# Chunks of 24 and 40 tiles in place of 16 and 48, four table stages in place of six, in a graph and mixture-of-experts layer on one core

## The chip, the cores and the metric

One core of a Trainium2 chip runs the program. The time is the device time of one execution in microseconds (us); it is given as the median of several runs. The engines are PE (TensorE), DVE (VectorE), ACT (ScalarE), POOL (GpSimd) and SP (SyncE, here only a queue that issues DMAs).

## The reference

8192 tokens of 128 channels go through a graph layer and then through a layer of 8 experts, of which each token takes two. Cut to what matters here:

```python
x = x + gnn(layernorm(x), adj, ...)     # adjacency product, two matmuls, two batch norms
flat = layernorm(x).reshape(-1, C)
probs = softmax(flat @ router_w.T)                       # 8 experts
topk_probs, topk_idx = top_k(probs, 2)
topk_probs = topk_probs / (sum(topk_probs) + 1e-09)
h = silu(flat @ w1[e].T) * (flat @ w3[e].T)              # e: an expert, 341 hidden channels
out = sum over the two chosen e of gate[e] * (h @ w2[e].T)
x = x + out
```

Only the products of the chosen experts are computed: tokens are sorted into lists of 128 rows of one expert (slots), once by their first choice and once by their second.

## The kernel before

A tile is 128 tokens; there are T = 64 tiles, in GR = 16 groups of four. The graph layer comes first and ends near 98 us. Then each group passes this pipeline:

- ACT applies the second batch norm (`bn_apply`, L420), PE turns the group back to rows (`back_to_rows`, L883);
- the sum x + gnn is made by DVE (`sums`, L624), or, for the groups for which `on_pool(g)` holds (4 to 11), by an ACT copy out of PSUM (`gx_out`, L426) and an addition on POOL (L336);
- PE transposes the sum (`x_cols`, L892), ACT copies it (`xT_out`, L432), PE makes the router's logits (`logits`, L900);
- DVE takes row statistics (`row_stats`, L629, one instruction a tile) for the second layer norm.

Routing is done in chunks of tiles, `CHUNKS = (16, 48)`. `route(c)` on DVE (L645 to L677) waits for the chunk's logits, picks the two best experts, tells PE (`sel_ok`), which counts ranks with four matmuls (`ranks`, L911 and L914), and writes the place of each token in the lists (semaphore `placed`). Three work arrays of the first routing lie in PSUM (`sel0`), those of the second in SBUF (`selx`). `route_end(c, 0)` and `route_end(c, 1)` turn the places into row numbers and gates (L696 to L693) and raise `routed`. On ACT the root, the exponentials and their table loads for the first routing stand at fixed groups of its loop.

POOL then scatters each tile of the chunk into `list1` in DRAM with one indirect DMA (L340, 64 in all). On POOL's queue the sums of its groups stand ahead of all scatters.

The experts run in two phases of FIRST = 71 slots, `list1` and then `list2`. A slot is: SP loads 128 rows (L265) into one of 40 ring places, ACT normalises (`z_rows`, L470, first phase only), PE transposes (`zT`, L949), ACT and DVE split z in a high and a low part (`z_hi`, L475; `z_lo`, L795), PE makes h13 (L963), ACT the SiLU (`silu`, L479), DVE the gating (`gated`, L799), PE transposes h (`hT`, L970), ACT copies it (L483), PE makes y (L978), DVE adds it with its gate (`y_add`, L805), and POOL scatters the rows, in phase one into `list2` (L347), in phase two into the output (L353). PE runs three slots interleaved. PE waits for `placed` of both routings ahead of its first slot. Between the phases PE runs 18 warm-up matmuls (`warm(4, 18)`, L850).

Which expert and which rows a slot has is read from tables that DVE computes in four steps (`table`, L714 to L738). The tables of phase one come in stages, `STAGE_ENDS = (16, 20, 26, 34, 46, 64)`: stage s covers the slots that are sure to be full once that many tiles are counted, to slot `DUE[s]`, here 9, 13, 19, 27, 39, 71. SP loads the slots of stage s when its table is there and its tiles are scattered:

```python
for s in range(STAGES):
    if s == STAGES - 1:
        pads()
    sp.wait_ge(tabled, s + 1)
    sp.wait_ge(sent[s], 16 * (STAGE_ENDS[s] - (STAGE_ENDS[s - 1] if s else 0)))
    ...
    loads(DUE[s - 1] if s else 0, DUE[s])
```

`pads()` waits for `counted` and writes blank rows (L249, 16 DMAs) behind the end of each expert's part of both lists. POOL waits for them ahead of its first scatter into `list2`:

```python
gp.wait_ge(padded2, 16 * (E + 1))
for g in range(FIRST):
    gp.wait_ge(y_ev, g + 1)
    gp.indirect_dma_start(list2, ...)
```

The order of each engine's work is the order in which the code is written.

Of the kernel before, what the change touches and what calls it, by code (L numbers as in the profile page):

```python
# [9 lines left out]
GR = T // GT  # L10
# [11 lines left out]
CHUNKS = (16, 48)  # L22
STAGE_ENDS = (16, 20, 26, 34, 46, 64)
STAGES = len(STAGE_ENDS)
# [21 lines left out]
def build(nc, x, adj, gw1, gw2, gvec, rw, w13, w2, out):  # L46
# [11 lines left out]
    with ExitStack() as ctx:  # L58
# [86 lines left out]
        sel0 = [ps[:, 5, (k + 1) * n0:(k + 2) * n0] for k in range(3)]  # L145
# [45 lines left out]
        SUM0, SUM1 = 4, 12  # L191
# [167 lines left out]
        def _(act):  # L359
# [90 lines left out]
            for g in range(GR):  # L450
# [5 lines left out]
                if g == G0 - 1:  # L456
                    root(slice(0, CHUNKS[0]))
                    table_of(ACT.Exp, 0)
                if g == G0 + 2:
                    exps(0)  # L460
                    table_of(ACT.Sqrt, 1)
# [40 lines left out]
        def _(dve):  # L502
# [129 lines left out]
            def route(c):  # L632
                t0, nt = chunk0[c], CHUNKS[c]
                d, key, pf = sel0 if c == 0 else selx
# [111 lines left out]

            G0 = CHUNKS[0] // GT
            sums(0)
            for g in range(1, G0):
                sums(g)  # L750
                row_stats(g - 1)
            row_stats(G0 - 1).then_inc(stat_ok, 1)
# [5 lines left out]
            first = runs[0:1, 0, :, CHUNKS[0]]  # L758
            late = range(SUM1, GR)
            for k, g in enumerate(late):  # L760
                sums(g)
                if k < 2:
                    table(2 * k, 0, DUE[0], first, lane[:, 0, :], False)
                    table(2 * k + 1, 0, DUE[0], first, lane[:, 0, :], False)
                else:
                    row_stats(G0 + 2 * k - 4)
                    row_stats(G0 + 2 * k - 3)
            for g in range(G0 + 4, GR):
                ins = row_stats(g)
# [4 lines left out]
            route_end(1, 0)  # L774
            route_end(1, 1)
            with nc.allow_low_precision(reason="places are whole numbers below 2**24"):
                V.tensor_copy(ctab[:, :].rearrange("p (k e) -> p k e", k=2),
                              runs[0:1, :, :, CHUNKS[1]]).then_inc(counted, 1)

            STEPS = 4  # L780
            STAGE_AT = (2, 6, 10, 16, 24)

            def between(g):

                for k, g0 in enumerate(STAGE_AT):
                    if g0 <= g < g0 + STEPS:
                        a, b = DUE[k], DUE[k + 1]
                        table(g - g0, a, b - a, runs[0:1, 0, :, STAGE_ENDS[k + 1] - CHUNKS[0]], lane[:, 0, :],
                              k + 1 == STAGES - 1)
# [32 lines left out]
        def _(pe):  # L822
# [101 lines left out]
            for g in range(GR):  # L924
# [5 lines left out]
                if g in (G0, G0 + 3):  # L930
# [111 lines left out]
```

## Time and profile before

| what | before |
|---|---|
| median of 3 runs (lowest to highest) | 478.13 us (477.9 to 480.83) |
| the profiled execution: its time, its span | 479.13 us, 477.3 us |
| PE busy (share of the span) | 428.4 us (90%) |
| DVE busy | 295.4 us (62%) |
| ACT busy | 271.2 us (57%) |
| POOL busy | 269.9 us (57%) |
| mean granted clock of PE, share of full speed | 0.958 |

Busy times are sums over the span; they don't say which engine a stretch waits for. The times in the rows below count from the start of the span; what lies around the span is 479.13 - 477.3 = 1.83 us. "[idle <-who]" behind a row is how long the engine stood idle ahead of it, and what released it.

### The profile page before, as it was taken

How to read it: one execution, taken by the hardware profiler on the slowest of the kernel's cores; microseconds unless marked ns; L12 is line 12 of the kernel's file. 1: busy time of each engine (PE TensorE's matmuls, PEld its weight loads, DVE VectorE, ACT ScalarE, POOL GpSimd, SP SyncE). 2: the span in 40 equal slices, each digit the busy share in tenths (PEclk: the TensorE clock that was granted, in tenths of full speed). 3: DMA queues.
4: the chain of work that ended last, by engine and by line, in shares of the span. 5: the costliest groups of instructions: out<-in, count | busy, mean ns of one | idle time of the engine just before them, and what ended most of it. 6: DMA issues, size and time to landing. Idle time of an engine off the chain costs nothing.

```text
span 477.3 us, 10220 instructions
## 1 busy us (share of the span) xinstructions
PE 428.4 (90%) x2907; PEld 383.7 (80%) x2907; DVE 295.4 (62%) x899; ACT 271.2 (57%) x655; POOL 269.9 (57%) x302
## 2 busy tenths in 40 slices
PE   0899989999914999999999999959999999999992
PEld 0666644489812999999999999849999999999992
DVE  5779648877599576776755555305555555555551
ACT  2588779269612567666666666205555555555551
POOL 3999753004770777772777777732444444454443
PEclk9999989999956799999999999989999999999997
DMA  7800242000012134366555322236773331010110
GB/s 208 250 9 1 83 125 74 0 2 0 30 53 63 47 83 111 95 159 122 160 155 155 129 90 94 89 100 187 200 200 104 102 91 37 24 35 31 33 34 12
DMA packets 38498, 42.74 MB, mean 90 GB/s; under 512 B 6896, under 2 KB 31519, under 8 KB 38449
## 3 DMA queue, kind: packets, MB, share of 16 engines
q1 hardware_dynamic: 30720, 24.92, 21.0%
q0 software_dynamic: 7728, 17.19, 10.5%
q8 instruction: 28, 0.46, 0.4%
q14 instruction: 22, 0.17, 0.1%
HBM read 23.08 MB, written 20.39 MB: 91 GB/s over the span
## 4 chain that ended last, share of the span: by engine, by line
PE 77%; DVE 9%; POOL 4%; ACT 3%; issue 3%; DMA 2%; SPq 0%; POOLq 0%; ACTq 0%; DVEq 0%
PE ps L963 27%; PE ps L978 18%; PE ps L970 9%; PE ps L845 6%; PE ps L866 5%; PE ps L949 4%; PE ps L837 3%; POOL list L347 2%; DVE st L629 2%; PE ps L872 1%; PE ps L850 1%; POOL arena L321 1%; DMA big<-list 1%; PE ps L900 1%; POOL rows L336 1%
## 5 line engine op out<-in xcount | busy, mean ns | idle before, releaser
L799 DVE TENSOR_TENSOR big<-ps,big 128x341 f32<-128x341 f32 x142 | 72.9, 513 | 104.5 <-ACT big L479 103.4
L963 PE MATMUL ps<-w13s,zTh 128*128 x568 | 127.2, 346 | 0.0
L479 ACT ACTIVATE big<-ps 128x341 f32<-128x341 f32 x142 | 64.5, 454 | 96.0 <-PE ps L963 95.3
L353 POOL DMA_INDIRECT out_rows<-big x71 | 69.7, 982 | 86.7 <-DVE big L805 79.1
L978 PE MATMUL ps<-w2s,hTs 114*128 (+1 forms) x852 | 118.5, 275 | 0.2
L978 PEld LDWEIGHTS ps<-w2s,hTs 114*128 114x128 f32 (+1 forms) x852 | 106.2, 191 | 0.6 <-issue 0.6
L963 PEld LDWEIGHTS ps<-w13s,zTh 128*128 128x128 f32 x568 | 90.5, 196 | 0.2
L347 POOL DMA_INDIRECT list<-big x71 | 70.0, 985 | 28.8 <-issue 18.9
L340 POOL DMA_INDIRECT list<-rows,place x64 | 61.5, 962 | 30.9 <-issue 18.8
L970 PE MATMUL ps<-ident,big 128*114 128x128 f32 x426 | 70.4, 274 | 0.2
L483 ACT ACTIVATE hTs<-ps 114x384 f32<-114x384 f32 x142 | 69.0, 486 | 2.0 <-PE ps L970 2.0
L963 PE MATMUL ps<-w13s,zTl 128*128 x284 | 68.9, 324 | 0.0
L475 ACT ACTIVATE zTh<-ps 128x128 fp32r<-128x128 f32 x142 | 39.3, 277 | 38.6 <-PE ps L949 38.6
L795 DVE TENSOR_TENSOR zTl<-ps,zTh 128x128 fp32r<-128x128 f32 x142 | 41.3, 291 | 27.3 <-ACT zTh L475 18.7
L970 PEld LDWEIGHTS ps<-ident,big 128*114 128x114 f32 x426 | 54.0, 136 | 4.0 <-DVE big L799 0.8
L805 DVE SCALAR_TENSOR_TENSOR big<-ps,big 128x128 f32<-128x128 f32 x142 | 49.8, 350 | 3.5 <-PE ps L978 3.3
L963 PEld LDWEIGHTS ps<-w13s,zTl 128*128 128x128 f32 x284 | 49.9, 192 | 0.0
L949 PE MATMUL ps<-ident,big 128*128 128x128 f32 x142 | 40.3, 284 | 10.3 <-DVE zTl L795 4.3
L321 POOL TENSOR_SCALAR arena<-rows,mean,rstd 128x128 f32<-128x128 f32 x48 | 37.3, 791 | 8.2 <-DVE rows L580 8.2
L470 ACT ACTIVATE big<-big 128x128 f32<-128x128 f32 x71 | 35.0, 494 | 2.5 <-DMA big<-list 2.5
L949 PEld LDWEIGHTS ps<-ident,big 128*128 128x128 f32 x142 | 20.6, 145 | 12.0 <-issue 7.0
L845 PE MATMUL ps<-aggT,gw1s 128*128 128x512 f32 x64 | 29.9, 593 | 0.0
(162 smaller groups left out, 481.4 us busy)
## 6 DMA issues: line engine op xcount, KB each, us to landing
big<-list SPq DMA_DIRECT2D x71, 131.0 KB, 2.3
big<-list SPq DMA_DIRECT2D x71, 67.0 KB, 2.1
st<-w_t SPq DMA_DIRECT2D x8, 341.0 KB, 6.2
list<-blank SPq DMA_DIRECT2D x9, 131.0 KB, 5.0
list<-big POOLq DMA_INDIRECT x71, 2.6
out_rows<-big POOLq DMA_INDIRECT x71, 2.3
list<-rows,place POOLq DMA_INDIRECT x64, 2.4
w2s<-w_t SPq DMA_DIRECT2D x8, 114.0 KB
```

Source lines behind the costliest of these rows:

```text
L340: gp.indirect_dma_start(list1, bass.IndirectOffsetOnAxis(place1[:, t:t + 1], 0), rows[:, t, :], None).then_inc(sent[sum(t >= n for n in ST ...
L347: gp.indirect_dma_start(list2, bass.IndirectOffsetOnAxis(ring[:, i, PLACE:PLACE + 1].bitcast(i32), 0), ring[:, i, :], None, bounds_check=E ...
L353: gp.indirect_dma_start(out, bass.IndirectOffsetOnAxis(ring[:, i, HOME:HOME + 1].bitcast(i32), 0), ring[:, i, 0:C], None, bounds_check=TOK ...
L479: S.activation(sil[:, g % 2, :], ps13[g % 2][:, 0:HF], ACT.Silu).then_inc(silu_ok, 1)
L483: S.activation(hTs[:, g % 2, :], psh, ACT.Copy).then_inc(hT_ok, 1)
L799: V.tensor_tensor(hsl[:, g % 2, 0:HF], ps13[g % 2][:, HF:2 * HF], sil[:, g % 2, :], ALU.mult).then_inc(h_ok, 1)
L805: V.scalar_tensor_tensor(ring[:, i, 0:C], psy[g % 2], ring[:, i, gate:gate + 1], ring[:, i, 0:C], ALU.mult, ALU.add).then_inc(y_ev, 1)
L845: mm(psH[b][:, h, :], gw1s[:, h * P:(h + 1) * P], aggT[:, b, :], start=True, stop=True).then_inc(hid_mm, 1)
L949: nc.tensor.transpose(psz, ring[:, i, ROW1:ROW2], ident[:, :]).then_inc(zT_mm, 1)
L963: ins = mm(o, z[:, b, :], w13_at(e, part, c0, n), start=st, stop=sp_)
L970: ins = nc.tensor.transpose(psh[:, j * P:(j + 1) * P], hsl[:, g % 2, j * KC:(j + 1) * KC], ident[:, :])
L978: ins = mm(psy[g % 2], hTs[0:k, g % 2, j * P:(j + 1) * P], w2_at(e, j, k), start=(j == 0), stop=(j == 2))
```

## The change

The first chunk has 24 tiles and the second 40. The stages end at 16, 28, 44 and 64 tiles (slots 9, 21, 37, 71), the first of them inside the first chunk. POOL sums groups 4 to 13. DVE does row statistics of groups 4 and 5 before the first routing, those of groups 6 to 15 after its last sum, and the four table steps of stage 0 behind its sums of groups 14 and 15. ACT's root and exponentials of the first routing stand at groups 6 and 9 instead of 3 and 6, PE's extra matmuls at groups 7 and 10, its ranks at group 8 instead of 6. Two of the three work arrays of the first routing stay in PSUM, the third is in SBUF. The end of the second routing (`route_end(1, 0)`, `route_end(1, 1)` and the copy that raises `counted`) stands inside the first two slots of phase one.

```diff
-CHUNKS = (16, 48)
-STAGE_ENDS = (16, 20, 26, 34, 46, 64)
+CHUNKS = (24, 40)
+STAGE_ENDS = (16, 28, 44, 64)
...
-        sel0 = [ps[:, 5, (k + 1) * n0:(k + 2) * n0] for k in range(3)]
+        sel0 = [ps[:, 5, n0:2 * n0], ps[:, 5, 0:n0]]
...
-        SUM0, SUM1 = 4, 12
+        SUM0, SUM1 = 4, 14
...
-                if g == G0 - 1:
+                if g == G0:
                     root(slice(0, CHUNKS[0]))
                     table_of(ACT.Exp, 0)
-                if g == G0 + 2:
+                if g == G0 + 3:
                     exps(0)
                     table_of(ACT.Sqrt, 1)
...
-                d, key, pf = sel0 if c == 0 else selx
+                d, key, pf = [*sel0, selx[2]] if c == 0 else selx
...
-            for k, g in enumerate(late):
+            for k, g in enumerate(range(SUM1, GR)):
                 sums(g)
-                if k < 2:
-                    table(2 * k, 0, DUE[0], first, lane[:, 0, :], False)
-                    table(2 * k + 1, 0, DUE[0], first, lane[:, 0, :], False)
-                else:
-                    row_stats(G0 + 2 * k - 4)
-                    row_stats(G0 + 2 * k - 3)
-            for g in range(G0 + 4, GR):
+                stage_table(2 * k, 0)
+                stage_table(2 * k + 1, 0)
+            for g in range(G0, GR):
                 ins = row_stats(g)
             ins.then_inc(stat_ok, 1)
             stats(1)
             ln_stats(slice(CHUNKS[0], T))
             runs = route(1)
-            route_end(1, 0)
-            route_end(1, 1)
-            with nc.allow_low_precision(reason="places are whole numbers below 2**24"):
-                V.tensor_copy(ctab[:, :].rearrange("p (k e) -> p k e", k=2),
-                              runs[0:1, :, :, CHUNKS[1]]).then_inc(counted, 1)
...
-            STAGE_AT = (2, 6, 10, 16, 24)
+            STAGE_AT = (2, 8, 18)
 
             def between(g):
 
+                if g < 2:
+                    route_end(1, g)
+                if g == 1:
+                    with nc.allow_low_precision(reason="places are whole numbers below 2**24"):
+                        V.tensor_copy(ctab[:, :].rearrange("p (k e) -> p k e", k=2),
+                                      runs[0:1, :, :, CHUNKS[1]]).then_inc(counted, 1)
...
-                if g in (G0, G0 + 3):
+                if g in (G0 + 1, G0 + 4):
                     for _ in range(5):
                         mm(ps[:, 2, 3 * P:], ident[:, :], ident[:, :], start=True, stop=True)
```

Three places in the order of the instructions. On DVE from the last passes of the second routing to the first slots, before (L677 writes the places, L696 to L693 is the routing's end, L777 the copy for `counted`, L795 z_lo, L799 the gating):

```order
L677 TENSOR_TENSOR arena<-ps,ran 128x768
L696 TENSOR_TENSOR arena<-arena 128x768
L698 TENSOR_REDUCE sm<-arena 128x48
L700 TENSOR_REDUCE place<-arena 128x48
L701 TENSOR_REDUCE rows<-arena 128x48
L690 SCALAR_TENSOR_TENSOR sm<-sm 128x48
L691 TENSOR_SCALAR sm<-sm 128x48
L692 RECIPROCAL rows<-sm 128x48
L693 TENSOR_TENSOR rows<-sm,rows 128x48
L777 CAST ctab<-ran 1x16
L795 TENSOR_TENSOR zTl<-ps,zTh 128x128 x2
L799 TENSOR_TENSOR big<-ps,big 128x341
```

and now (six lines further down in the code: L791 the copy, L801 z_lo, L805 the gating):

```order
L677 TENSOR_TENSOR arena<-ps,ran 128x640
L801 TENSOR_TENSOR zTl<-ps,zTh 128x128 x2
L696 TENSOR_TENSOR arena<-arena 128x640
L698 TENSOR_REDUCE sm<-arena 128x40
L700 TENSOR_REDUCE place<-arena 128x40
L701 TENSOR_REDUCE rows<-arena 128x40
L805 TENSOR_TENSOR big<-ps,big 128x341
L801 TENSOR_TENSOR zTl<-ps,zTh 128x128
L690 SCALAR_TENSOR_TENSOR sm<-sm 128x40
L691 TENSOR_SCALAR sm<-sm 128x40
L692 RECIPROCAL rows<-sm 128x40
L693 TENSOR_TENSOR rows<-sm,rows 128x40
```

The routing's end moved behind the first two z_lo, four instructions of it in front of the first gating and five with the copy in front of the second.

On DVE between the first routing and the second, before:

```order
L733 TENSOR_SCALAR rtab<-arena 1x9
L736 TENSOR_TENSOR arena<-arena 1x8
L738 MEMSET arena 1x1
L624 TENSOR_TENSOR rows<-ps,rows 128x4x128
L629 BN_STATS st<-rows 128x6 x8
L624 TENSOR_TENSOR rows<-ps,rows 128x4x128
L629 BN_STATS st<-rows 128x6 x40
L554 TENSOR_TENSOR rs<-st 128x48
```

and now:

```order
L720 TENSOR_SCALAR arena<-arena 1x9
L721 TENSOR_TENSOR arena<-num,arena 1x72
L624 TENSOR_TENSOR rows<-ps,rows 128x4x128
L724 TENSOR_TENSOR arena<-arena 1x8
L725 TENSOR_TENSOR arena<-arena 1x72
...
L736 TENSOR_TENSOR arena<-arena 1x8
L738 MEMSET arena 1x1
L629 BN_STATS st<-rows 128x6 x40
L554 TENSOR_TENSOR rs<-st 128x40
```

The last sum stands ahead of the second half of stage 0's table instead of behind it, and all statistics that are left behind both.

On POOL, the end of its queue (the sums L336, the scatters L340 and L347):

```order
 L328 CAST w13s<-st 128x682
 L330 TENSOR_TENSOR w13s<-st,w13s 128x682
-L336 TENSOR_TENSOR rows<-rows,st 128x4x128 x8
+L336 TENSOR_TENSOR rows<-rows,st 128x4x128 x10
 L340 DMA list<-rows,place 66688x134 x64
 L347 DMA list<-big 66688x262 x71
```

Two sums more stand ahead of the same 64 scatters.

## Rows read from the trace of the kernel before

**Rows 1.** The table by stages: busy us of each engine, granted clock, DMA share

```profile
161.00:175.00 14.00, 13.42 (x104) 13.03 (x103) 9.49 (x45) 9.03 (x27) 10.64 (x12) 1.00 0.27 75
175.00:240.00 65.00, 65.00 (x507) 64.12 (x506) 47.12 (x166) 44.17 (x127) 44.06 (x46) 1.00 0.51 126
...
318.00:324.00 6.00, 4.70 (x17) 4.32 (x18) 1.29 (x4) 1.29 (x5) 0.00 (x0) 0.50 0.67 181
```

**Rows 2.** Timelines of DVE, then ACT: start us, us, what, [idle before <-releaser]

```profile
130.59 7.80 DVE L629 BATCH_NORM_STATS2 st<-rows 128x6 f32<-128x128 f32 x40
...
150.40 1.44 DVE L677 TENSOR_TENSOR arena<-ps,ran 128x768 f32<-128x768 f32 x1
151.87 0.96 DVE L696 TENSOR_TENSOR arena<-arena 128x768 f32<-128x768 f32 x1
...
155.57 0.27 DVE L795 TENSOR_TENSOR zTl<-ps,zTh 128x128 fp32r<-128x128 f32 x1
...
158.60 0.52 DVE L799 TENSOR_TENSOR big<-ps,big 128x341 f32<-128x341 f32 x1 [1.60 <-ACT big L479]
...
160.52 0.52 DVE L799 TENSOR_TENSOR big<-ps,big 128x341 f32<-128x341 f32 x1 [1.08 <-ACT big L479]
...
150.05 0.86 ACT L470 ACTIVATE big<-big 128x128 f32<-128x128 f32 x2
```

**Rows 3.** Timeline of all engines at the seam of the two phases

```profile
305.98 0.35 DVE L805 SCALAR_TENSOR_TENSOR big<-ps,big 128x128 f32<-128x128 f32 x1 [0.66 <-PE ps L978]
...
306.43 8.01 PE L850 MATMUL ps<-gw1s,ident 128*128 128x256 f32 x36 [0.49 <-issue]
...
318.60 0.45 PE L949 MATMUL ps<-ident,big 128*128 128x128 f32 x1 [4.16 <-DMA big<-list]
```

**Rows 4.** The chain that ended last, at the seam: start us, us, what

```profile
314.01 2.11 DMA list<-big
316.36 2.11 DMA big<-list
320.22 1.71 PE ps L963 x6
...
324.69 0.95 PE ps L963 x6
```

**Rows 5.** Timeline of POOL from the sums to the end of phase one

```profile
106.32 1.25 POOL L336 TENSOR_TENSOR rows<-rows,st 128x512 f32<-128x512 f32 x1 [26.55 <-ACT st L426]
...
111.25 1.18 POOL L336 TENSOR_TENSOR rows<-rows,st 128x512 f32<-128x512 f32 x1 [2.09 <-ACT st L426]
...
122.55 1.19 POOL L336 TENSOR_TENSOR rows<-rows,st 128x512 f32<-128x512 f32 x1 [1.00 <-ACT st L426]
...
143.07 0.96 POOL L340 DMA_INDIRECT list<-rows,place  x1 [0.30 <-issue]
155.85 0.96 POOL L340 DMA_INDIRECT list<-rows,place  x1 [11.82 <-DVE rows L693]
...
223.71 1.00 POOL L347 DMA_INDIRECT list<-big  x1 [7.52 <-DMA list<-blank]
```

**Rows 6.** Timeline of SP's DMA issues

```profile
146.23 26.18 SPq L265 DMA_DIRECT2D big<-list  x13
...
199.43 8.47 SPq L265 DMA_DIRECT2D big<-list  x12
208.65 3.49 SPq L249 DMA_DIRECT2D list<-blank  x7
```

**Rows 7.** Groups by line and shape: busy us, mean ns, idle us before

```profile
L646 DVE TENSOR_TENSOR arena<-ps,sm 128x384 f32<-128x384 f32 x1 | 0.6, 557 | 0.0
...
L646 DVE TENSOR_TENSOR ps<-ps,sm 128x128 f32<-128x128 f32 x1 | 0.3, 300 | 0.0
```

**Rows 8.** Timeline of DVE, line 557 in the two routings

```profile
106.55 1.05 DVE L557 SCALAR_TENSOR_TENSOR rt<-rs 128x16 f32<-128x16 f32 x1
...
139.01 0.21 DVE L557 SCALAR_TENSOR_TENSOR rt<-rs 128x48 f32<-128x48 f32 x1
```

More of the change, by code:

```diff
@@ L745, in stage_table @@
                 table(step, n0, DUE[s] - n0, runs[0:1, 0, :, t], lane[:, 0, :], s == STAGES - 1)
+            counted_in = {}
+            def stage_table(step, s):
+                n0 = DUE[s - 1] if s else 0
+                c = int(STAGE_ENDS[s] > CHUNKS[0])
+                table(step, n0, DUE[s] - n0, counted_in[c][0:1, 0, :, STAGE_ENDS[s] - chunk0[c]], lane[:, 0, :],
+                      s == STAGES - 1)
             G0 = CHUNKS[0] // GT
             sums(0)
-            for g in range(1, G0):
+            for g in range(1, SUM0):
                 sums(g)
                 row_stats(g - 1)
-            row_stats(G0 - 1).then_inc(stat_ok, 1)
+            for g in range(SUM0 - 1, G0):
+                ins = row_stats(g)
+            ins.then_inc(stat_ok, 1)
             stats(1)
@@ L757, in _ @@
             route_end(0, 1)
-            first = runs[0:1, 0, :, CHUNKS[0]]
-            late = range(SUM1, GR)
-            for k, g in enumerate(late):
+            counted_in[0] = runs
+            for k, g in enumerate(range(SUM1, GR)):
                 sums(g)
-                if k < 2:
-                    table(2 * k, 0, DUE[0], first, lane[:, 0, :], False)
-                    table(2 * k + 1, 0, DUE[0], first, lane[:, 0, :], False)
-                else:
-                    row_stats(G0 + 2 * k - 4)
-                    row_stats(G0 + 2 * k - 3)
-            for g in range(G0 + 4, GR):
+                stage_table(2 * k, 0)
+                stage_table(2 * k + 1, 0)
+            for g in range(G0, GR):
                 ins = row_stats(g)
@@ L773, in _ @@
             runs = route(1)
-            route_end(1, 0)
-            route_end(1, 1)
-            with nc.allow_low_precision(reason="places are whole numbers below 2**24"):
-                V.tensor_copy(ctab[:, :].rearrange("p (k e) -> p k e", k=2),
-                              runs[0:1, :, :, CHUNKS[1]]).then_inc(counted, 1)
+            counted_in[1] = runs
             STEPS = 4
-            STAGE_AT = (2, 6, 10, 16, 24)
+            STAGE_AT = (2, 8, 18)
             def between(g):
+                if g < 2:
[4 more added lines that the diff above has]
+                                      runs[0:1, :, :, CHUNKS[1]]).then_inc(counted, 1)
                 for k, g0 in enumerate(STAGE_AT):
                     if g0 <= g < g0 + STEPS:
-                        a, b = DUE[k], DUE[k + 1]
-                        table(g - g0, a, b - a, runs[0:1, 0, :, STAGE_ENDS[k + 1] - CHUNKS[0]], lane[:, 0, :],
-                              k + 1 == STAGES - 1)
+                        stage_table(g - g0, k + 1)
                 if 32 <= g < 32 + STEPS:
```

## The prediction, made before the changed kernel was run

> **What bounds the kernel now.** I read the table by stages first, then the chain that ended last, then POOL's, SP's and DVE's own rows. PE runs 507 matmuls in the 65 us from 175 to 240 [rows 1]; a slot has 16 (one transpose of z, six of h13, three of hT, six of y), so a slot takes 65 x 16 / 507 = 2.05 us and PE has no hole there. In steady state nothing but PE matters, and the change takes no matmul away. What can be won lies in two other places.
>
> First, the front. Phase one's first z_lo stands at 155.57, right behind the last instruction of the second routing on DVE [rows 2]. Second, the seam between the phases. PE's last slot of phase one is summed by 306.33 (305.98 + 0.35), 18 warm-up matmuls (36 records, 8.01 us) follow to 314.44, and then PE idles until 318.60 [rows 3]. The chain names the reason: phase two's first load (316.36 to 318.47) stands behind the landing of the last list2 scatter, issued by POOL at 314.01 [rows 4]. POOL issues the 71 scatters of L347 from 223.71 [rows 5] to 314.01, one in 90.3 / 70 = 1.29 us, without a hole, so it was late from its first one; that one waited 7.52 us for the blank rows that SP writes (DMA list<-blank), after POOL had finished 64 list1 scatters. SP starts those pads at 208.65, after the twelve loads of stage 4 [rows 6], and 15.06 us later POOL may go. PE is also at 0.50 of its clock, the lower of its two levels, from 318 to 324, after the idle stretch [rows 1]. So the seam is POOL- and SP-bound, the rest PE-bound.
>
> **The change part by part.**
>
> *Ten sums on POOL, ahead of the scatters.* The eight sums start between 106.32 and 122.55, seven intervals [rows 5]. Two of them contain a table load on ACT and are about 2.09 + 1.18 = 3.3 us (the idle before the 111.25 sum and the sum ahead of it); the other five are (16.23 - 6.6) / 5 = 1.93. With ten there are nine intervals, two with table loads: 7 x 1.93 + 6.6 = 20.1, so the last sum starts at 126.4, not 122.55: 3.9 us later. The scatters follow the last sum directly: from 127.7 instead of 123.8 (122.55 + 1.19). The first stage still takes 16 tiles, so SP's first load goes out at 146.23 + 3.9 = 150.1 [rows 6]. A load lands in about 2.2 us (316.36 to 318.47 took 2.11 [rows 4]): 152.4. The second slot lands half a microsecond later, two z_rows and z_hi follow (half of 0.86 each [rows 2], and 0.3 us), and z_lo(0) stands at 153.7. Before, ACT had these rows at 150.05, when its tables were loaded [rows 2], so loads did not bind; now they do.
>
> *The second routing, 40 tiles instead of 48.* DVE's last 40 row statistics start at 130.59 and the places are written at 151.84 (150.40 + 1.44) [rows 2]. Now two table steps stand between the last sum and the same 40 statistics: eight small instructions, 1.7 us as an estimate at the 0.21 of a small one [rows 8]. The routing itself shrinks: a pass over 384 columns takes 0.557, one over 128 takes 0.300 [rows 7], 1.0 ns a column, so 12 passes with 64 columns fewer give 0.8; the sum of places, 1.44 for 768 columns, is a sixth shorter, 0.24. That is 1.0 back against 1.7 lost: places at 152.5 at the latest. The first transpose of z needs them and the first load's z_rows, which end at 152.9; so the places are in time, and what the smaller routing saves is not seen.
>
> *The tail of the second routing inside slots 0 and 1.* It is 151.87 to 155.57, 3.7 us [rows 2]; with 40 tiles about 2.1 us (the multiply and three reductions) goes in front of the first gating and 1.2 us in front of the second. DVE waits 1.60 and 1.08 us for ACT there [rows 2], so gating is 0.5 and then 0.6 late, and PE has about as much room until its hT. I take 0.1. Were PE at full clock in these slots, DVE would bind and the tail would cost up to 1 us, but the clock would give back more. Moved along: `routed`, and so POOL's first scatter of the second chunk, now about 5.4 us behind z_lo(0), at 159.1 (155.85 before). POOL's own 24 scatters end at 127.7 + 24 x 1.26 = 157.9 (0.96 and 0.30 idle [rows 5]), so it waits a microsecond at most. Behind `counted` only SP's pads are queued, and they come much later.
>
> Front: 153.7 + 0.1 against 155.57, that is **-1.8 us** for phase one. Ends: -3.5 if the clock is up as well, +1 if POOL's sums run 3 us later than worked out.
>
> *Stages.* Stage 1 needs tile 28, four scatters after `routed`, as before: 159.1 + 3.8 + 3.2 (the 16th scatter at 143.07 to the load at 146.23 [rows 5, 6]) = 166.1; its table lets SP load from about 168 (the 13 loads from 146.23 end at 172.41 [rows 6]; the last four are stage 1's and began near 170; less 1.8), so the existing stall there (0.58 us of PE, 14.00 - 13.42 in the stretch 161 to 175 [rows 1]) stays as it is. Stage 2 needs tile 44, the 20th scatter, at 183.1: loads from 186.3, slot 21 wanted at about 195. Three tables in place of five change nothing that PE sees, since PE had no hole where they ran.
>
> *Pads and list2.* Sixteen loads of stage 2 at (208.65 - 199.43) / 12 = 0.77 us take SP to 198.6 [rows 6]; pads go out there, ten us earlier, and are down 15.06 us later at 213.7. POOL's last list1 scatter ends at 159.1 + 40 x 1.26 = 209.5, so it still waits for the pads, 4 us. The last list2 scatter could start at 213.7 + 90.3 = 304.0; the last sum of phase one is ready at 306.33 - 1.8 = 304.5. The two meet: scatter at 304.6 instead of 314.01. The load then lands at 318.47 - 9.4 = 309.1.
>
> *What is late next at the seam: PE's own warm-up.* The 18 matmuls run in order ahead of phase two's first transpose, to 314.44 - 1.8 = 312.6. So that transpose moves from 318.60 to 312.7, 5.9 us, not 9.4. There is a reserve of 3.5 us before POOL would bind again. PE comes to phase two without the idle stretch. At low clock the first two h13 take 1.71 each, then 0.95 [rows 4]; hT and the transposes add 0.3: 2 x 0.76 + 0.3 = 1.8, and 0.3 for the first transpose and the wait behind it at half speed. The pause for z_lo stays, under 1 us; PE's pause of 0.58 us between 161 and 175 left the clock at 1.00 [rows 1]. I take **-2.1** (1.8 + 0.3); 0 if the clock falls all the same.
>
> Sum: -5.9 - 2.1 = **-8.0 us**. The profiled execution took 479.13 us (span 477.3), so 471.1; the three runs' median of 478.13 is 1.0 below it, which gives **470.1 us**.
>
> **A row that speaks against it.** DVE's L557 took 1.05 us at 106.55 and ended 0.03 us after POOL's sum (106.32 + 1.25) [rows 5], while a later execution of that line, over 48 columns, took 0.21 [rows 8]: an instruction of DVE that reads two operands in SBUF can stand until POOL's sum is over. The first routing still runs beside the sums, and its third work array moves from PSUM to SBUF, so ahead of `sel_ok` one more instruction (L652) reads two operands in SBUF. By the row a hit costs up to the length of a sum, 1.2 us, and if PE then stands at ranks(0), sums and first load come that much later. The bounds are 0 and 1.2 us; I take 0, since the sums before came 1.93 us apart beside the first routing too. The Trainium skill ("SBUF — State Buffer", "Who interferes with whom") has the rule: a DVE instruction with two SBUF inputs and a GpSimd instruction that reads SBUF exclude each other. By that rule, the trace agrees; it would give the 1.2 us.
>
> **Rivals.**
> *Pads no earlier* (a chance of 0.07). If SP's pads or their landing kept the 223.7 start of list2, because they now compete with list1 scatters, the last scatter would be at 314.0 and phase two where it was: 478.1. It decides from a start of L347 later than 217.5 (304.0 + 3.5 for the last), then costs one for one, and the clock falls again. Against: pads and scatters already overlapped from 208.65 to 216.
>
> *A routing instruction held by a sum* (0.06): -6.8 in place of -8.0, 471.3.
>
> *The clock at the seam or a late front* (0.17). Clock low after all, or z_lo(0) 2 us later: 472 to 474.
>
> *Clock up from the front* (0.10). PE's pause between ranks and first transpose shrinks; if it keeps 1.0, 1 to 2 us more: 468.6.
>
> *Slower than before* (0.03). POOL and DVE hold each other up all through the first routing, as in the 1.05 us row. If all nine intervals between sums became 3.3 us, the last sum would start at 136.0, 9.6 us after my 126.4; z_lo(0) at 163.3, +7.7 on before, and with the seam's -6.2 the kernel would take 479.6. It decides from an average interval of 3.1 us; before it was 2.3.
>
> *Forecast* (0.57): 469 to 472.
>
> **The numbers.** A measurement of this kernel tells about 1%, 4.8 us, from no change, so faster means below 473.3. Forecast, held instruction, early clock and 0.12 of the 0.17 lie there: 0.85. Same 0.12, slower 0.03. The range covers the forecast, the early clock and the late front: 467.0 to 474.0.
>
> **What would show it.** L336 ten times, the last starting near 126.4; SP's first load near 150; first z_lo near 153.7, DVE idle before it; a wait of POOL of 3 to 5 us for list<-blank near 210 to 214; last L347 right behind the last sum near 304.6; no DMA wait of PE before phase two's first transpose, whose releaser is PE's own queue; granted clock 1.0 right after. It would be wrong if PE waits for ranks or loads in new places (slots 9, 21, 37), or if L347 starts after 217.5.

## The result, and the profile after

| what | after | before, run beside it |
|---|---|---|
| median (lowest to highest) | 474.67 us (472.65 to 475.87), 8 runs | 479.54 us (477.9 to 483.66), 8 runs |
| ratio of the times | 0.9914, 95% interval 0.9886 to 0.9943 | |
| the profiled execution: time, span | 475.21 us, 473.4 us | 479.13 us, 477.3 us |
| mean granted clock | 0.953 | 0.958 |

The kernel is faster by 0.9%, 4 to 5 us. The forecast was 8 us; 474.67 lies above 470.1 and just above the range's upper end of 474.0. Against the 478.13 us that the forecast started from, the ratio gives 474.0 (0.9914 x 478.13): 0.7 us of the miss is the base, the rest is the kernel. Some executions of a kernel are disturbed, with lower clocks and longer times; the comparisons leave them out.

The table by stages after (busy us of PE, PEld, DVE, ACT, POOL, then granted clock, DMA share, GB/s):

```profile
128.00:130.00 2.00, 2.00 (x16) 2.00 (x15) 0.00 (x0) 1.37 (x3) 1.57 (x2) 0.70 0.00 0
130.00:132.00 2.00, 2.00 (x12) 2.00 (x10) 1.45 (x8) 0.60 (x1) 1.70 (x2) 0.50 0.10 34
...
161.00:175.00 14.00, 13.98 (x102) 13.59 (x100) 9.45 (x39) 8.29 (x24) 9.59 (x10) 0.93 0.23 66
175.00:240.00 65.00, 64.37 (x498) 63.44 (x499) 45.11 (x144) 44.35 (x129) 45.12 (x47) 1.00 0.52 134
...
318.00:324.00 6.00, 5.70 (x41) 5.11 (x40) 2.91 (x8) 3.12 (x9) 0.07 (x1) 1.00 0.64 175
```

Two rows differ from before. From 318 to 324 PE runs at its upper level (2.4 GHz, 41 matmuls) where it ran 17 at half [rows 1]: what was forecast. But from about 129 on, with the last groups' matmuls of the router loop still to do, the clock is at 0.50 (1.2 GHz); before it stayed at 1.00 until 133, where PE had nothing left to do. POOL's timeline after, in groups of rows as in [rows 5]:

```profile
107.51 1.18 POOL L336 TENSOR_TENSOR rows<-rows,st 128x512 f32<-128x512 f32 x1 [26.56 <-ACT st L426]
...
111.40 1.26 POOL L336 TENSOR_TENSOR rows<-rows,st 128x512 f32<-128x512 f32 x1 [1.05 <-ACT st L426]
...
128.26 1.18 POOL L336 TENSOR_TENSOR rows<-rows,st 128x512 f32<-128x512 f32 x1 [0.58 <-ACT st L426]
129.61 1.20 POOL L340 DMA_INDIRECT list<-rows,place  x1 [0.17 <-issue]
...
149.11 1.27 POOL L340 DMA_INDIRECT list<-rows,place  x1 [0.30 <-issue]
...
218.74 1.00 POOL L347 DMA_INDIRECT list<-big  x1 [5.89 <-DMA list<-blank]
```

Ten sums, then the scatters; the 149.11 one is the 16th, which SP's first load waits for. The first sum stands 1.19 us later than before (107.51 against 106.32), though nothing ahead of it was changed: over all profiles of this study it lay between 105.06 and 107.83, so times below are also given from the first sum on. SP's issues, answering [rows 6]:

```profile
152.54 51.35 SPq L265 DMA_DIRECT2D big<-list  x37
204.64 9.34 SPq L249 DMA_DIRECT2D list<-blank  x16
```

The second routing's end on DVE and the first slots, answering [rows 2], and the second load's z_rows on ACT:

```profile
154.37 1.31 DVE L677 TENSOR_TENSOR arena<-ps,ran 128x640 f32<-128x640 f32 x1
157.21 0.29 DVE L801 TENSOR_TENSOR zTl<-ps,zTh 128x128 fp32r<-128x128 f32 x1 [1.53 <-ACT zTh L475]
...
155.29 0.49 ACT L470 ACTIVATE big<-big 128x128 f32<-128x128 f32 x1 [0.34 <-DMA big<-list]
```

The places are written at 155.68 (151.84 before) and z_lo(0) stands at 157.21 (155.57 before). The seam, answering [rows 3]:

```profile
307.97 0.35 DVE L811 SCALAR_TENSOR_TENSOR big<-ps,big 128x128 f32<-128x128 f32 x1 [0.66 <-PE ps L984]
...
308.46 8.01 PE L856 MATMUL ps<-gw1s,ident 128*128 128x256 f32 x36 [0.54 <-issue]
...
316.31 0.27 PE L955 MATMUL ps<-ident,big 128*128 128x128 f32 x1
```

Phase two's first transpose has no DMA wait; it stands right behind the warm-ups, with 4.16 us of idle time gone. In the chain behind it every h13 takes 0.94 to 0.96, where [rows 4] has 1.71 first.

Where the span's 3.9 us went (each line a difference of two starts):

| stretch | before | after | change | forecast |
|---|---|---|---|---|
| start to first sum on POOL | 106.32 | 107.51 | +1.2 | 0 |
| first sum to z_lo(0) | 49.25 | 49.70 | +0.4 | -1.8 |
| z_lo(0) to last y_add | 150.41 | 150.76 | +0.4 | 0 |
| last y_add to phase two's first transpose | 12.62 | 8.34 | -4.3 | -4.1 |
| phase two's first transpose to the end | 158.70 | 157.09 | -1.6 | -2.1 |

The seam is as forecast; the front is not.

### The profile page after: what moved, and what is told of

The parts are those of the page before. It is cut to its first block, busy times and chain, and to the rows that moved or that the text cites. A ratio compares the mean times of both kernels' runs of the same rounds, so it can differ in the third digit from the quotient of the medians.

```text
span 473.4 us, 10190 instructions
## 1 busy us (share of the span) xinstructions
PE 433.2 (92%) x2907; PEld 387.7 (82%) x2907; DVE 293.9 (62%) x865; ACT 272.7 (58%) x657; POOL 273.9 (58%) x304
## 4 chain that ended last, share of the span: by engine, by line
PE 82%; POOL 5%; ACT 3%; DVE 3%; issue 2%; DMA 2%; SPq 1%; POOLq 0%; ACTq 0%; DVEq 0%
PE ps L969 28%; PE ps L984 19%; PE ps L976 10%; PE ps L851 6%; PE ps L872 5%; PE ps L955 4%; POOL list L340 3%; PE ps L843 3%; PE ps L856 3%; PE ps L878 1%; PE ps L906 1%; POOL arena L321 1%; DMA big<-list 1%; PE ps L889 1%; POOL rows L336 1%
## 5 line engine op out<-in xcount | busy, mean ns | idle before, releaser
L805 DVE TENSOR_TENSOR big<-ps,big 128x341 f32<-128x341 f32 x142 | 72.9, 514 | 104.1 <-ACT big L479 103.2
L347 POOL DMA_INDIRECT list<-big x71 | 70.5, 993 | 27.2 <-issue 18.3
L340 POOL DMA_INDIRECT list<-rows,place x64 | 62.4, 976 | 21.0 <-issue 19.1
L801 DVE TENSOR_TENSOR zTl<-ps,zTh 128x128 fp32r<-128x128 f32 x142 | 41.3, 291 | 23.6 <-ACT zTh L475 14.7
L336 POOL TENSOR_TENSOR rows<-rows,st 128x512 f32<-128x512 f32 x10 | 12.0, 1198 | 36.5 <-ACT st L426 36.5
L851 PE MATMUL ps<-aggT,gw1s 128*128 128x512 f32 x64 | 30.8, 607 | 0.0
```

What stands on the lines that cost most here:

```text
L340: gp.indirect_dma_start(list1, bass.IndirectOffsetOnAxis(place1[:, t:t + 1], 0), rows[:, t, :], None).then_inc(sent[sum(t >= n for n in ST ...
L347: gp.indirect_dma_start(list2, bass.IndirectOffsetOnAxis(ring[:, i, PLACE:PLACE + 1].bitcast(i32), 0), ring[:, i, :], None, bounds_check=E ...
L805: V.tensor_tensor(hsl[:, g % 2, 0:HF], ps13[g % 2][:, HF:2 * HF], sil[:, g % 2, :], ALU.mult).then_inc(h_ok, 1)
L851: mm(psH[b][:, h, :], gw1s[:, h * P:(h + 1) * P], aggT[:, b, :], start=True, stop=True).then_inc(hid_mm, 1)
```

## The experiments

Five rounds each. The kernel before ran beside them at 480.22 us (the first four), 480.72 (the next four) and 479.72 (the last three). A ratio below is to these.

**e1: the changed kernel a second time**, since one profile of the front could be an accident of its clock.

```diff
+
```
(a blank line in the file; lines are one further down, sums at L337, z_lo at L802)

> The changed kernel once more, unaltered, as the level for the runs beside it. Theory A (the granted clock fell at 129 us while PE was still in the router loop, and that is what kept the front from coming earlier): the fall comes at a varying point of the loop, so times spread between about 472.5 and 475.5, and this profile's first z_lo stands between 154.5 and 157.5. Theory B (the front is bound by the first load, behind ten sums and sixteen scatters): the first z_lo follows the first load by 2 to 3 us in every profile, and the places are written well ahead of it. The start of the first POOL sum (107.51 against 106.32 before, in code that was not changed) should scatter by about a microsecond between profiles.

475.12 us, ratio 0.9900 (0.9875 to 0.9926): the same time. Its profiled execution took 473.0. The clock by stages:

```profile
128.00:130.00 2.00, 2.00 (x21) 1.94 (x20) 1.39 (x5) 0.79 (x2) 1.52 (x3) 1.00 0.00 0
130.00:132.00 2.00, 2.00 (x22) 2.00 (x20) 1.86 (x10) 0.60 (x1) 1.70 (x2) 1.00 0.20 69
```

DVE, then ACT and POOL:

```profile
151.18 1.30 DVE L678 TENSOR_TENSOR arena<-ps,ran 128x640 f32<-128x640 f32 x1
155.41 0.29 DVE L802 TENSOR_TENSOR zTl<-ps,zTh 128x128 fp32r<-128x128 f32 x1 [2.94 <-ACT zTh L476]
...
153.78 0.49 ACT L471 ACTIVATE big<-big 128x128 f32<-128x128 f32 x1 [2.44 <-DMA big<-list]
154.73 0.49 ACT L471 ACTIVATE big<-big 128x128 f32<-128x128 f32 x1 [0.46 <-DMA big<-list]
...
127.09 1.18 POOL L337 TENSOR_TENSOR rows<-rows,st 128x512 f32<-128x512 f32 x1 [0.58 <-ACT st L427]
...
143.83 1.25 POOL L341 DMA_INDIRECT list<-rows,place  x1 [0.30 <-issue]
145.38 1.27 POOL L341 DMA_INDIRECT list<-rows,place  x1 [0.30 <-issue]
146.96 1.27 POOL L341 DMA_INDIRECT list<-rows,place  x1 [0.30 <-issue]
148.53 0.95 POOL L341 DMA_INDIRECT list<-rows,place  x1 [0.30 <-issue]
```

Here the clock stays up through the loop, the places are down at 152.48, 0.02 from the forecast, and still z_lo(0) is at 155.41: ACT waits 2.44 us for the first load and 0.46 for the second. So there are two front limits. With a full clock the load binds, and it is late by its own chain, SP issues it at 151.65 (forecast 150.1): last sum 127.09 (forecast 126.4), the 16th scatter 20.1 us after the first (forecast 19.2), three of them taking 1.25 to 1.27 in place of 0.96. Each of the three begins 0.05 to 0.07 us after one of DVE's passes of the second routing with two inputs in SBUF (L650 at 143.76, L653 at 145.33, L656 at 146.90 in this file). Before, scatters 14 to 16 (140.54 to 144.03) lay beside such passes too, but none began so close behind the start of one, and they took 0.96. That these starts are the reason is read from the rows and was not tested by a run. With a falling clock, as in the first profile, the places bind. Both give z_lo(0) 49.0 to 49.7 us after the first sum, where it was 49.25 before.

**e2: more of PE's extra matmuls in the router loop**, to keep the clock up.

```diff
-                if g in (G0 + 1, G0 + 4):
+                if g in (G0 + 1, G0 + 4, G0 + 5, G0 + 6):
```

> Five more small matmuls behind groups 11 and 12 of PE's router loop. Theory A: the clock stays at 1.00 to the end of the loop, DVE's last sum stands 2 us earlier (131.7 for 133.7), the places at about 153.6, and the first load becomes the bound: 1 to 1.6 us faster than the changed kernel. Theory B: no change. Third possibility: the extra matmuls cost their own 0.4 to 2.2 us on the way to the last group and eat the gain: 0 to 1 us slower.

474.89 us, ratio 0.9893 (0.9859 to 0.9928): nothing won. In its profile the clock fell near 121, earlier than in the changed kernel's own. The row by stages:

```profile
120.00:128.00 8.00, 8.00 (x44) 7.88 (x43) 6.62 (x17) 6.18 (x12) 3.48 (x3) 0.57 0.01 2
```

PE is busy for all 8 us and still at half clock in most of them; from 128 on the clock is at 1.00 again. The last sum came 23.3 us after the first (20.7 in e1), z_lo(0) 51.7 after it. So the ten more matmuls did not keep the clock up in this profile, and the median shows no gain. In e3, which has none of them, it fell at the same point.

**e3: the tail of the second routing ahead of slot 0 again.**

```diff
+            route_end(1, 0)
+            route_end(1, 1)
+            with nc.allow_low_precision(reason="places are whole numbers below 2**24"):
+                V.tensor_copy(ctab[:, :].rearrange("p (k e) -> p k e", k=2),
+                              runs[0:1, :, :, CHUNKS[1]]).then_inc(counted, 1)
...
-                if g < 2:
-                    route_end(1, g)
-                if g == 1:
-                    ...
```

> The changed kernel with the end of the second routing in front of the first slot again, as before. If the places bind the first slot (theory A, as in the profile of the changed kernel, where they are written at 155.68 and z_lo follows at 157.21), z_lo(0) moves to 155.68 + 3.2 = 158.9, 1.7 us later, less 0.3 for the gatings that are no longer late: 1.4 us slower than the changed kernel. If the first load bound (theory B, places 2 us ahead of it), 1 us slower or less.

474.78 us, ratio 0.9882 (0.9851 to 0.9913): the same as with the tail inside (474.67, 475.12). The timeline of DVE, and ACT's first z_rows:

```profile
158.74 0.22 DVE L784 CAST ctab<-ran 1x16 int32<-1x16 f32 x1
158.93 0.29 DVE L800 TENSOR_TENSOR zTl<-ps,zTh 128x128 fp32r<-128x128 f32 x1
...
157.19 0.49 ACT L470 ACTIVATE big<-big 128x128 f32<-128x128 f32 x1 [2.90 <-DMA big<-list]
```

ACT waited 2.90 us for the load, and z_hi ended at 158.90 (158.64 + 0.26), just as DVE was through with the tail. The tail's 3.4 us filled a wait that was there anyway. (Here too the clock fell early, at about 121, and was back at 1.00 from 128; this execution's front is long, 51.7 us.) This holds where the load binds; e5, and e9 beside e11, show what the tail's place is worth where it does not.

**e4: 12 warm-up matmuls at the seam in place of 18**, to test what is late there.

```diff
-                    warm(4, 18)
+                    warm(4, 12)
```

> 12 warm-up matmuls between the phases instead of 18. My reading of the seam: phase two's first load lands near 314.0 in the changed kernel, PE's own warm-ups end at 316.47. With 12 they end at 313.8, PE waits a few tenths for the load, the clock stays: 2.2 to 2.4 us faster than the changed kernel. Rival: something else than PE's queue (landing of the load, the table's registers) holds the first transpose: no change. Second rival: the clock falls in the shorter pause: 0 to 0.5 us faster.

472.35 us, ratio 0.9833 (0.9809 to 0.9858), 2.3 and 2.8 us faster than the two measurements of the changed kernel. All engines at the seam:

```profile
305.46 5.42 PE L856 MATMUL ps<-gw1s,ident 128*128 128x256 f32 x24 [0.40 <-issue]
306.50 0.99 POOL L347 DMA_INDIRECT list<-big  x1 [0.30 <-issue]
311.11 0.30 PE L955 MATMUL ps<-ident,big 128*128 128x128 f32 x1 [0.23 <-DMA big<-list]
```

Six matmuls fewer are 2.6 us less (8.01 - 5.42), and the transpose comes 0.23 us after the load. That PE's own warm-up is what is late next, as forecast, is shown by this. From the transpose to the end it takes 157.1 us, as after 18: twelve leave it as fast as eighteen did.

**e5: eight sums on POOL in place of ten**, the rest as changed. Groups 12 and 13 are DVE's again, and the four table steps stand at the first two of its late sums.

```diff
-        SUM0, SUM1 = 4, 14
+        SUM0, SUM1 = 4, 12
...
-                stage_table(2 * k, 0)
-                stage_table(2 * k + 1, 0)
+                if k < 2:
+                    stage_table(2 * k, 0)
+                    stage_table(2 * k + 1, 0)
```

> The changed kernel with POOL summing groups 4 to 11 only; DVE sums 12 to 15, the four table steps behind 12 and 13. This takes two sums off POOL ahead of its scatters: SP's first load should go out 45.2 us after the first POOL sum minus 3.9, so about 41 us after it instead of 45.0 to 45.2. Theory B (first load binds): z_lo(0) comes 1.3 us earlier where the clock holds, until the places bind (46.1 us behind the first sum plus 1.5). Theory A (places bind, through the late sums and the clock): no gain, and 0.5 to 1 us lost, since DVE has two sums more. Both together: within 1 us of the changed kernel, with the places written 1 to 4 us after the first load's rows are there.

471.78 us, ratio 0.9794 (0.9753 to 0.9835), 2.9 us less than the changed kernel. POOL, ACT and DVE:

```profile
123.24 1.20 POOL L336 TENSOR_TENSOR rows<-rows,st 128x512 f32<-128x512 f32 x1 [1.33 <-ACT st L426]
127.07 1.19 POOL L340 DMA_INDIRECT list<-rows,place  x1 [2.63 <-DVE rows L693]
...
152.28 0.99 ACT L470 ACTIVATE big<-big 128x128 f32<-128x128 f32 x2
...
152.22 1.31 DVE L677 TENSOR_TENSOR arena<-ps,ran 128x640 f32<-128x640 f32 x1
154.91 0.29 DVE L802 TENSOR_TENSOR zTl<-ps,zTh 128x128 fp32r<-128x128 f32 x1 [1.38 <-ACT zTh L475]
```

POOL's last sum starts 15.5 us after the first, not 20.7, and POOL then waits for the first routing's end; the scatters start 19.3 us after the first sum (22.1 after the change), SP loads 42.05 us after the first sum (45.03 after the change), and z_rows finds its rows there. z_lo(0) is 47.13 us after the first sum. This is the front's gain that was forecast (-1.8 on 49.25), plus 0.3, although the clock fell to 0.50 at about 129.5 here too. So undoing that part alone shows what the two extra sums on POOL took away. Against the change the places come 2.4 us earlier (45.7 us after the first sum, 48.2 there). Against the kernel before they come no earlier (45.5 there), and the gain lies behind them: z_lo(0) follows by 1.4 us in place of 3.7, since the tail no longer stands between.

**e6: the kernel before with the new stages alone.**

```diff
-STAGE_ENDS = (16, 20, 26, 34, 46, 64)
+STAGE_ENDS = (16, 28, 44, 64)
...
-            STAGE_AT = (2, 6, 10, 16, 24)
+            STAGE_AT = (2, 8, 18)
```

> The kernel before with the four stages (16, 28, 44, 64) alone; chunks of 16 and 48, eight sums, tail outside as before. SP reaches its pads after tile 44 (the 28th scatter of the second chunk, 189.9) plus 3.2 plus 16 loads at 0.77: 205.4 instead of 208.65. If pads bind list2's start (my reading of the 7.52 us wait) the last list2 scatter moves from 314.0 to 310.8 and phase two with it: 3.2 us faster than before, clock still low behind the seam. If the 48 scatters of the second chunk bind it (they end at 216.2), the limit is 7.5 us, so the same 3.2. Rival: the coarser second stage makes slot 9 or 19 wait: 0 to 2 us slower.

478.64 us, ratio 0.9968 (0.9937 to 1.0000): about 1.5 us, half of what was expected. The profiled execution took 484.85 us, so no rows of it are read. A reading from the code alone: SP's pads stand behind slot 37's loads in place of slot 39's, two loads of 0.77 us earlier ([rows 6]: (208.65 - 199.43) / 12), and the stages' 44th tile is still the 28th scatter of the second chunk, not the 20th. This was not tested further.

**e7: the changed kernel with the pads ahead of stage 2's loads, and 10 warm-ups.**

```diff
-                if s == STAGES - 1:
+                if s == 2:
                     pads()
...
-                    warm(4, 18)
+                    warm(4, 10)
```

> The changed kernel with SP's pads ahead of the loads of stage 2 instead of ahead of stage 3, and 10 warm-up matmuls at the seam. L347 should start when POOL's list1 scatters end (about 212.9, no wait for list<-blank), 5 us earlier, and run down its backlog before the phase ends, so the last list2 scatter follows the last sum directly; load 4.6 us later; warm-ups end 4.5 us after it. First transpose of phase two at last sum + 4.8 instead of + 8.2 us: 3.4 us faster than the changed kernel, about 0.9 us faster than with 12 warm-ups alone. Rival: pads ahead of stage 2 make its loads late and slot 21 waits.

473.13 us, ratio 0.9838 (0.9793 to 0.9882), no better than e4, where 0.9 us better was expected. The seam:

```profile
308.39 0.98 POOL L347 DMA_INDIRECT list<-big  x1 [0.31 <-issue]
...
313.06 0.30 PE L955 MATMUL ps<-ident,big 128*128 128x128 f32 x1 [1.12 <-DMA big<-list]
```

The last list2 scatter can't stand before the last slot's sum is there (306.99 + 0.35), whatever the pads do, and it stood 1.05 us behind it; from its issue to the transpose two DMAs take 4.7 us. Ten warm-ups (4.56 us) leave 1.12 us of waiting, so fewer than twelve gain nothing here. In the front the load bound again (z_rows waited 2.53 us for it, at full clock).

**e8: the kernel before with its pads one stage earlier**, and nothing else of the change.

```diff
-                if s == STAGES - 1:
+                if s == 4:
                     pads()
```

> The kernel before with one line changed: SP issues its pads ahead of the loads of stage 4 instead of stage 5. Pads then start near 193, are down near 208, and L347 starts when the 64 list1 scatters end, at 216.3 instead of 223.7. Last list2 scatter at 306.7, load lands at 311.2, PE's 18 warm-ups end at 314.4 and bind: phase two starts 4.1 us earlier and at full clock (1.8 us more). If the whole gain of the change is this seam, this kernel is 6 us faster than before, no slower than the changed kernel. Rival: chunks and tail have a share of it: then it gains 3 us or less. Second rival: stage 4's loads come late behind the pads and slot 27 waits for 1 to 2 us.

474.22 us, ratio 0.9844 (0.9796 to 0.9892): as fast as the whole change. POOL and PE:

```profile
217.86 1.00 POOL L347 DMA_INDIRECT list<-big  x1 [0.30 <-issue]
...
307.71 8.01 PE L850 MATMUL ps<-gw1s,ident 128*128 128x256 f32 x36 [0.40 <-issue]
309.00 0.99 POOL L347 DMA_INDIRECT list<-big  x1 [0.30 <-issue]
...
315.56 0.27 PE L949 MATMUL ps<-ident,big 128*128 128x128 f32 x1
```

No wait for list<-blank; the transpose right behind the warm-ups, 157.1 us to the end. From first sum to the end this kernel's span has 365.0 us, the changed kernel's 365.9 and (e1) 364.8, the kernel before 371.0. So the seam's gain needs no other chunks or stages, and those, with ten sums, add nothing to it.

**e9: eight sums and 12 warm-ups.** The edits of e5 and e4 together.

```diff
-        SUM0, SUM1 = 4, 14
+        SUM0, SUM1 = 4, 12
...
-                    warm(4, 18)
+                    warm(4, 12)
```

> The change with eight sums on POOL in place of ten (as in e5) and 12 warm-up matmuls at the seam in place of 18 (as in e4). Theory, the two gains lie in different places and add up: 3.0 us in the front, 2.8 us at the seam, so 474.7 - 5.8 = 468.9 us, a ratio of 0.975 to the kernel before; the last list2 scatter near 306, phase two's first transpose near 310.8 at full clock with a DMA wait under 0.5 us. Rival, list2 already binds with eight sums (its last scatter at 306.1 in e5, the last sum of phase one at 304.7): the warm-ups give at most 1.5 us, 470.3 us, and the transpose waits over 1 us for its load.

470.10 us, ratio 0.9789 (0.9733 to 0.9845). The first transpose of phase two:

```profile
311.66 0.30 PE L956 MATMUL ps<-ident,big 128*128 128x128 f32 x1 [0.73 <-DMA big<-list]
```

Between the two theories (468.9 and 470.3): with eight sums phase one ends earlier against list2, whose first scatter was at 216.71, and part of the warm-ups' gain turns into a wait of 0.73 us. (That first scatter varies by itself: in e5, with the same code up to there, it was at 214.38.)

**e10: e9 with the pads ahead of stage 2's loads.**

```diff
-                if s == STAGES - 1:
+                if s == 2:
                     pads()
```

> As e9, and SP's pads ahead of stage 2's loads in place of stage 3's. Theory: POOL's first list2 scatter stands right behind its last list1 scatter, near 211 to 212, and the last one right behind the last sum of phase one, near 305, so the load for phase two is there before the warm-ups end; if e9 shows a DMA wait at the seam, that much is won (0 to 1.3 us, 468.3 us), if it shows none, nothing (468.9). Rival: the pads ahead of stage 2's loads delay those loads by 5 to 7 us and PE waits in slots 21 to 25, then 1 to 3 us are lost (471).

468.28 us (465.99 to 469.72), ratio 0.9773 (0.9732 to 0.9814): the fastest of all, by 11.4 us ahead of the kernel before and by 6.4 ahead of the change. It beats e9 by 1.8 us at the medians, with intervals that overlap. ACT, POOL and PE:

```profile
149.74 0.49 ACT L470 ACTIVATE big<-big 128x128 f32<-128x128 f32 x1 [1.17 <-DMA big<-list]
...
155.03 0.54 PE L977 MATMUL ps<-ident,big 128*114 128x128 f32 x3 [1.13 <-DVE big L806]
...
207.41 1.00 POOL L347 DMA_INDIRECT list<-big  x1 [0.30 <-issue]
...
302.43 0.98 POOL L347 DMA_INDIRECT list<-big  x1 [0.30 <-issue]
...
307.01 0.30 PE L956 MATMUL ps<-ident,big 128*128 128x128 f32 x1 [0.22 <-DMA big<-list]
```

List2 starts right behind list1, and the DMA wait at the seam is 0.22 us. Slots 21 to 25 did not suffer: z_lo(0) to the last y_add is 149.8 us (150.4 before). Here the clock held through the router loop, and places came 43.9 us after the first sum against 45.7 in e9, the front took 45.3 us against 47.2; the code up to there is the same, so these 1.9 us are not the pads'. What can be the pads' is the seam, 6.0 us from the last y_add to the first transpose against 6.8 in e9. The row at 155.03 is the tail's price at full clock: PE waits 1.13 us for the first gating, whose SiLU had ended at 153.34 while DVE was still at the tail's first four instructions (to 154.55); in e9, where these slots run at half clock, this wait is 0.20.

**e11: the kernel before with earlier pads and 12 warm-ups.**

```diff
-                if s == STAGES - 1:
+                if s == 4:
                     pads()
...
-                    warm(4, 18)
+                    warm(4, 12)
```

> The kernel before with two numbers changed: SP's pads ahead of stage 4's loads (as in e8) and 12 warm-ups in place of 18. Theory, seam gains add up as in e4: e8's 474.2 less 2.8, 471.4 us. If the change of stages and chunks is worth anything beyond its earlier pads, e9 is faster than this one, by 2 to 3 us. Rival: with its later list2 (309.0 for the last scatter in e8, 1.65 us behind the last sum of phase one) the load binds and the six matmuls give at most 1.2 us, 473.0.

471.85 us, ratio 0.9866 (0.9812 to 0.9920); its profile shows 0.50 us of DMA wait at the seam. Beside it in the same rounds, e10 is 3.6 us faster and e9 1.8. The intervals of e9 and e11 overlap. This is what the chunks, the stages and the tail's place are worth together once POOL has eight sums. In the profiles it lies in the front, 47.2 us from first sum to z_lo(0) in e9 against 49.3 here, and there in the tail's place: the places come 45.7 and 45.5 us after the first sum, z_lo(0) 1.4 and 3.7 behind them. The smaller second routing brought the places forward only in e10 (43.9), where the clock held. Chunks and tail were not tried apart with eight sums.

The fronts together, us from the first sum on POOL to each event (from the timelines):

| kernel | last sum | SP's first load | places | z_lo(0) | clock falls near |
|---|---|---|---|---|---|
| before | 16.2 | 39.9 | 45.5 | 49.2 | 133 |
| e8, e11 (before, early pads) | 16.2 | 39.9 | 45.5 | 49.3 | 134 or later |
| after | 20.7 | 45.0 | 48.2 | 49.7 | 129 |
| e1 (after) | 20.7 | 45.2 | 46.1 | 49.0 | after 136 |
| e4 (after, 12 warm-ups) | 20.7 | 44.7 | 47.7 | 49.3 | 127 |
| e7 (after, early pads) | 20.7 | 45.5 | 46.1 | 49.1 | after 136 |
| e2 | 23.3 | 47.0 | 50.2 | 51.7 | 121 |
| e3 | 23.3 | 48.1 | 48.3 | 51.7 | 121 |
| e5, e9 (eight sums) | 15.5 | 42.0 | 45.7 | 47.1, 47.2 | 129 |
| e10 (eight sums) | 15.5 | 41.9 | 43.9 | 45.3 | 133 |

## Why the prediction was off

**The step that failed is the front, "-1.8 us for phase one".** It measured +0.4 in the first profile, -0.3 in e1, 0.0 in e4 and -0.2 in e7, each against 49.25 from first sum to z_lo(0); e2 and e3 had +2.4 and +2.5. The chain was named rightly, POOL's sums ahead of the scatters ahead of the load, and in e1, e3 and e7 the load did bind (in the first profile, e2 and e4 the places did). But it was sized too short in its links: the ten sums took 20.7 us and not 20.1; the scatters to the 16th took 20.1 in e1 and e7 and not 19.2, since some lasted 0.3 longer beside the second routing's passes (19.2 to 19.9 in the other four); from the first z_rows to z_lo it takes 1.63 us (155.41 - 153.78), not the 1.3 between my 152.4 and 153.7, with the transpose at half clock in e1. In e1 these are 0.6, 0.9 and 0.3, and z_lo(0) is 1.7 us late on the forecast. Against the kernel before, the two sums more cost 4.5 us at the last sum (20.7 - 16.2) and 5 us at SP's first load, 3.9 and 3.9 in the forecast.

**"Places at 152.5 at the latest" held only where the clock did.** In e1 they were at 152.48; in the first profile at 155.68, 48.2 us after the first sum in place of 46.1, because the last groups ran at half clock. The forecast took the clock of the router loop from before, where it stayed up until PE had nothing to do. The case for a late front was there (0.17, "z_lo(0) 2 us later", 472 to 474), but as the less likely one, and its price was about right: the forecast's own terms with the front at 0 give 471.9, and with 0.7 of base and the measured -1.6 at the clock 473.1, 1.6 below the 474.67.

**The seam was right.** First transpose against last y_add: -4.3 measured, -4.1 forecast; the releaser is PE's own queue; the clock is up, and gives 1.6 of the 2.1 taken. Pads went out at 204.64 in place of 198.6 and list2 began at 218.74 in place of 213.7, which is past the 217.5 that the forecast had named as the sign of "pads no earlier". The sign came and its price did not: 217.5 was worked out for a phase one that ends near 304.5, and it ended at 308.32 (307.97 + 0.35), so the last scatter at 309.57 was 1.25 us behind it and inside the reserve of 3.5 us. A limit for list2 has to be counted from the end of phase one, not from the start of the span.

**The tail in slots 0 and 1 costs nothing**, as taken (0.1), where the load binds and these slots start at half clock: e3 is level with the change. At full clock the forecast had up to 1 us for it, and e10 shows PE waiting 1.13 us for the first gating. **The stages** opened no new waits of PE: it idles 0.02 us in the stretch 161 to 175 and 0.63 in 175 to 240, one pause of 0.65 at 175.63, where it had 0.58 and 0.00 before [rows 1]; the pause is the old one, some us later.

**The held DVE instruction came four times** (twice before: L557 at 106.55, 1.05 us, and L533 at 113.32, 1.07), and not at no cost to DVE. DVE's timeline after, between the sums of POOL at 111.40, 113.12, 118.64 and 120.40:

```profile
111.52 1.19 DVE L556 TENSOR_TENSOR rv<-st 128x24 f32<-128x24 f32 x1
...
113.14 1.21 DVE L560 TENSOR_TENSOR rv<-rt,rv 128x24 f32<-128x24 f32 x1
...
118.80 1.09 DVE L531 TENSOR_TENSOR rt<-rows 128x24 f32<-128x24 f32 x1
...
120.77 0.94 DVE L660 TENSOR_TENSOR sm<-sm,rows 128x24 f32<-128x24 f32 x1
```

Each ends 0.05 to 0.07 us after a sum does (111.40 + 1.26 = 112.66 and 111.52 + 1.19 = 112.71, and so on) and would take about 0.2: 3.6 us of DVE in the first routing. The line that the prediction had in view, L652, was not held (0.37 us at 117.00): no sum was running then, one ended at 116.54 and the next began at 118.64. With ten sums no one waited for that routing, since POOL's scatters stood behind the sums; with eight, POOL waits 2.63 us for it (e5). Whether an end to these holds would then bring the loads forward wasn't tried. The Trainium skill ("SBUF — State Buffer", "Who interferes with whom") has a DVE instruction with two SBUF inputs and a GpSimd instruction that reads SBUF shut each other out; these four rows agree.

**What stays open.** The graph layer ahead of the first sum took 1.2 us longer in the first profile, 1.1 us of it in PE's first matmuls (eight of L843 in 2.08 us from 15.97 and four of L851 in 2.54, against 1.80 and 1.72 before), at a granted clock that reads 1.00 in both; why is not known. Over all profiles this stretch varies by 2.8 us with no code of it changed. From first sum to the end the change won 5.1 us in its profile and 6.2 in e1, against 4.9 and 5.1 at the medians: up to 1 us between traces and medians is not placed. And why the clock falls inside the router loop in one execution and not in another of the same code isn't settled; of the nine profiles with the changed loop it did so before the loop's end in six (after, e2, e3, e4, e5, e9) and not in three (e1, e7, e10; in e10 it fell 0.5 us ahead of the end), and in none of the three read here with the old loop (before, e8, e11). The order of PE's extra matmuls and ranks in that loop is what differs; undoing that alone wasn't tried.

## What to carry to other kernels

Work moved to an engine delays everything that is queued behind it there: before counting what the giver saves, add up the taker's chain to the next event that someone waits for, with the durations that its instructions will have beside their new neighbours. Where an edit has several parts, look for the one line that gives the largest term alone; here a call moved one stage up equalled the whole change, and of the parts around it the routing's tail, moved behind the first slots, paid only after another, the ten sums, was taken back. After a wait at a seam is gone, resize what was put there to fill it (18 warm-ups to 12).

## What the runs showed of the hardware

The granted clock of TensorE fell to 0.50 in the router loop while its rows show it busy: 8.00 of 8 us from 120 to 128 in e2, at 0.57, with 1.00 again behind it. Between two executions of the same instructions (the first profile and e1) it fell at 129 in one and was still 1.00 at 136 in the other, with places 2.1 us apart from the first sum. Three indirect scatters on POOL took 1.25 to 1.27 us in place of 0.96 (e1, 143.83 to 146.96); each began 0.05 to 0.07 us behind the start of a DVE pass with two inputs in SBUF, and the scatters ahead of and behind them took 0.96. DVE's small instructions with two inputs in SBUF took 0.94 to 1.21 us in place of about 0.2 where a POOL sum ran, and ended 0.05 to 0.07 us after it.
